# Attention in tiles of 32 queries by four key ranges, scored as eight array tiles, with VectorE taking masked copies and transposes in turn

## The chip, the cores and the metric

The kernel runs on one core of one Trainium2 chip. The metric is the device time of one execution in microseconds (us). The kernel before was run three times; its median is 3581.3 us, and the runs lie between 3577.77 and 3589.04 us. One more execution was profiled, and all rows below come from that one.

## The reference, cut to what matters

There are N = 4096 nodes with 512 features, and a symmetric 4096 x 4096 adjacency matrix of 0 and 1 that is sparse and has ones on its diagonal. All data are float32. Layer 0 is masked attention in 8 heads of 64 dimensions; layer 1 sums at most 64 neighbours of each node and applies two linear maps.

```python
h = jnp.maximum(_layernorm(x, axis=-1), 0.0)
# layer 0, per head: q from h, k = x2, vv = v, 64 dimensions each
scores = jnp.einsum('hnd,hmd->hnm', q, k)
scores = jnp.where(adj > 0, scores, NEG_FILL)
attn = jax.nn.softmax(scores, axis=-1)
out = jnp.einsum('hnm,hmd->hnd', attn, vv)
x = x + out
# layer 1: h again by layernorm and relu
keep = Ab & (jnp.cumsum(Ab.astype(jnp.int32), axis=1) <= neibor_num)
nb_mean = keep @ h / jnp.maximum(cnt, 1.0)
x = x + leaky_relu(h @ W_line.T + b_line) + leaky_relu(nb_mean @ W_nb.T + b_nb)
```

## The kernel before

The program has four stages, one after the other: `attention_inputs` (layer norm, transposed queries to memory as `q_scr`, the first masks), `attention`, `linear` and `neighbours`. The change is in `attention` and in what is prepared for it.

A step of `attention` is 256 queries of one head, as two blocks `b` of 128; there are 16 steps to a head and 128 steps in all. TensorE makes the scores of a block as `ps` (L414): 128 queries are the weights, 512 keys stream through, and each chunk takes two matmuls. The weights `q_st` hold the query split into a high and a low part, and the 128 rows of `k_st` hold the 64 dimensions of the key twice, again high and low, in a format that streams in one pass; GpSimd makes these splits (L656, L658 for the queries, L136 and L138 for the keys of the next head, which go through memory as `k_scr`). VectorE takes 1024 keys at a time out of `ps`, adds the mask and keeps the running maximum in `cmax` (L741). When a block's four pieces are there it reduces `cmax` to `nmax` (L498), one number per query and so per partition, and ScalarE takes the exponential with `nmax` as its bias and sums the rows into `rsum` (L537).

The product with the values needs the probabilities turned, with the keys on the partitions. Half of the keys (`prt`) is turned by TensorE (L435, 32 transposes of 128x128 in a step) and copied from `pt` to `pt_sb` by ScalarE (L546). The other half (`prx`) is turned by VectorE in blocks of 32x32 (L505), which leaves the blocks on the wrong partitions; SyncE moves them by DMA into `ptx`, 16 transfers in a step (`move_quadrants`). The value product (L452, L455) streams 256 queries through two column tiles of the array, one fed from `ptx` and one from `pt_sb`, in four bursts a step. Two small matmuls add the two tiles (L422), and ScalarE divides (L562).

All engines follow one order, written out in slots: `step_at(p, i, lag)` says which step is due in slot `i` for work that lags by `lag` slots. A group of 32 slots, two steps, is one pass of a hardware loop. Exponentials lag the scores by 9 slots (`X_LAG`), TensorE's transposes by 24 (`T_LAG`), the value product by 35 (`V_LAG`). During the first head the adjacency matrix is loaded by GpSimd (`weights<-in_adj`), converted to masks by VectorE (L159) and stored for later heads (`mask_scr`).

A wait that is followed by `passed(...)` is carried by an instruction of the engine's sequencer; other waits are carried by the working instruction itself.

Of the kernel before, what the change touches and what calls it, by code (L numbers as in the profile page):

```python
# [14 lines left out]
P = 128  # L15
# [7 lines left out]
CW = 512  # L23
CPB = N // CW
CPS = RB * CPB
# [3 lines left out]
UPS = N // ROWS  # L29
PIECES = 4  # L30
PW = N // PIECES
QUADS = P // 32
XPIECES = PIECES // 2
QW = XPIECES * PW // QUADS
TG = 2
TGS = N // 2 // P // TG
TRING = 8
BURSTS = 4
BK = N // 2 // P // BURSTS
QPP = QUADS // XPIECES  # L40
X_DONE = 16 * QPP * QUADS
# [19 lines left out]
KC = 8  # L61
KL = 4
CPL = CPB // KL
KW = N // KC
assert UPS == CPS and KC == CPB == SPH // 2 and KL == 4 and BURSTS in (2, 4)
# [8 lines left out]
def passed(eng, sem):  # L74


    eng.sem_inc(sem, 1)  # L77


def build(nc, x, adj, x2t, v, wnb_t, bnb, wline_t, bline, out):  # L80
# [5 lines left out]
    k_scr = nc.dram_tensor("k_scr", (H - 1, P, N), FR).ap()  # L86
    with ExitStack() as kernel_ctx:
# [3 lines left out]
        with ExitStack() as ctx:  # L91
# [3 lines left out]
            with ExitStack() as phase:  # L95
# [3 lines left out]
                attention(nc, phase, common, adj, x2t, v, q_scr, mask_scr, k_scr, att_scr, layer_1)  # L99
# [8 lines left out]
def shared_tensors(nc, ctx, weights):  # L108
# [9 lines left out]
    c.k_st = sb("k_st", [P, N], FR)  # L118
    c.v_st = sb("v_st", [P, NB, DH], F32)
# [5 lines left out]
    c.fold = sb("fold", [P, P], F32)  # L125
    c.s_ident = sem("s_ident")

    c.s_khi, c.s_ksplit = (sem(f"s_{n}") for n in ("khi", "ksplit"))
# [4 lines left out]
def split_keys(pool, c, dst, raw, n):  # L133


    pool.tensor_copy(dst, raw).then_inc(c.s_khi, 1)  # L136
    pool.wait_ge(c.s_khi, n + 1)
    pool.tensor_tensor(dst[DH:], raw[DH:], dst[DH:].bitcast(F32), ALU.subtract).then_inc(c.s_ksplit, 1)  # L138


class MaskSteps:
# [8 lines left out]
    def load(self, pool, adj, t, k):  # L150

        pool.dma_start(self.c.adj_raw[:, k % 2, :], adj[bass.ds(t * P, P), :]).then_inc(self.s_adj[k % 2], 16)

    def convert(self, dve, p, k, b):

        cols = slice(b * (N // 2), (b + 1) * (N // 2))
        dve.wait_ge(self.s_adj[k % 2], 16 * (MPP // 2 * p + k // 2 + 1))
# [12 lines left out]
def attention_inputs(nc, ctx, c, x, adj, x2t, v, q_scr, mask_scr):  # L170
# [8 lines left out]
    XB = NB // LG  # L179
# [10 lines left out]
    k_raw = sb("k_raw0", [P, N], F32)  # L190
# [6 lines left out]
    LK = 2  # L197
    s_k0 = [sem(f"s_k0{g}") for g in range(LK)]
    s_v0 = sem("s_v0")
# [11 lines left out]
    with nc.Block() as block:  # L211
        @block.sync
        def _(sp):
            rows = x.rearrange("(g t p) c -> g p t c", g=LG, p=P)
            for g in range(LG):
                sp.dma_start(xs[:, g * XB:(g + 1) * XB, :], rows[g]).then_inc(s_x[g], 16)
# [11 lines left out]
        def _(dve):  # L228
            for t in range(NB):
                if t % XB == 0:  # L230
                    dve.wait_ge(s_x[t // XB], 16)
# [958 lines left out]
```

## Time and profile before

| what | value |
|---|---|
| median of 3 runs | 3581.3 us (3577.77 to 3589.04) |
| profiled execution: its own time / its span | 3579.14 us / 3577.3 us |
| TensorE matmul busy (L414, L435, L452 and L455 among others) | 3303.3 us, 92% of the span |
| VectorE busy | 2573.0 us, 72% |
| ScalarE busy | 2157.0 us, 60% |
| GpSimd busy | 426.0 us, 12% |
| granted TensorE clock, mean | 0.97 of full |
| first score matmul / last write of `att_sb` | 121.05 us / 2817.99 us |

Busy shares are means over stages with different limits. The span is the time from the first to the last instruction of the profiled execution; the own time is what the run was timed at.

### The profile page before, as it was taken

How to read it: one execution, taken by the hardware profiler on the slowest of the kernel's cores; microseconds unless marked ns; L12 is line 12 of the kernel's file. 1: busy time of each engine (PE TensorE's matmuls, PEld its weight loads, DVE VectorE, ACT ScalarE, POOL GpSimd, SP SyncE). 2: the span in 40 equal slices, each digit the busy share in tenths (PEclk: the TensorE clock that was granted, in tenths of full speed). 3: DMA queues.
4: the chain of work that ended last, by engine and by line, in shares of the span. 5: the costliest groups of instructions: out<-in, count | busy, mean ns of one | idle time of the engine just before them, and what ended most of it. 6: DMA issues, size and time to landing. Idle time of an engine off the chain costs nothing. (4 is left out here: it accounts for less than half of the span.)

```text
span 3577.3 us, 66205 instructions
## 1 busy us (share of the span) xinstructions
PE 3303.3 (92%) x19712; PEld 2275.4 (64%) x19712; DVE 2573.0 (72%) x4024; ACT 2157.0 (60%) x3892; POOL 426.0 (12%) x684
## 2 busy tenths in 40 slices
PE   1688889999999999999999999999999899699999
PEld 1455556666666666666666666666666444388887
DVE  3566667776777677677767767776777466699996
ACT  2455556776777677667767766776677422355553
POOL 2111111111111111111111111111000000000000
PEclk9789999999999999999999999999999899899999
DMA  8999998889889888888898898888887434377775
GB/s 220 241 262 261 267 273 244 236 244 248 236 238 242 231 244 236 239 234 242 237 250 238 237 254 225 232 240 236 224 226 212 105 104 117 104 184 182 181 176 129
DMA packets 407340, 780.92 MB, mean 218 GB/s; under 512 B 217312, under 2 KB 258272, under 8 KB 369888
## 3 DMA queue, kind: packets, MB, share of 16 engines
q1 hardware_dynamic: 377872, 658.18, 67.5%
q0 software_dynamic: 28928, 118.51, 13.1%
q10 hardware_dynamic: 464, 3.15, 0.3%
q8 instruction: 57, 0.93, 0.1%
q14 instruction: 19, 0.16, 0.0%
HBM read 429.39 MB, written 81.79 MB: 143 GB/s over the span
## 5 line engine op out<-in xcount | busy, mean ns | idle before, releaser
L414 PE MATMUL ps<-k_st,q_st 128*128 128x512 f32 x4096 | 1361.0, 434 | 106.9 <-DVE cmax L741 33.8
L546 ACT ACTIVATE pt_sb<-pt 128x512 f32<-128x512 f32 x1024 | 605.8, 592 | 877.2 <-PE pt L435 877.0
L452 PE MATMUL po<-ptx,v_st 128*64 128x256 f32 x4096 | 1011.7, 391 | 32.9 <-DMA ptx<-prx 28.0
L455 PE MATMUL po<-pt_sb,v_st 128*64 128x256 f32 x4096 | 1011.9, 391 | 0.0
L741 DVE CUSTOM_DVE_ANT_0 prx<-ps,mask 128x1024 f32<-128x1024 f32 x512 | 627.0, 1225 | 394.5 <-PE ps L414 363.8
L414 PEld LDWEIGHTS ps<-k_st,q_st 128*128 128x128 f32 x4096 | 666.0, 193 | 358.3 <-issue 173.5
L741 DVE CUSTOM_DVE_ANT_0 prt<-ps,mask 128x1024 f32<-128x1024 f32 x512 | 617.3, 1206 | 290.8 <-PE ps L414 280.6
L452 PEld LDWEIGHTS po<-ptx,v_st 128*64 128x64 f32 x4096 | 526.5, 138 | 448.6 <-issue 226.6
L505 DVE STREAM_TRANSPOSE prx<-prx 128x1024 f32<-128x1024 f32 x512 | 635.0, 1240 | 2.4 <-ACT prx L537 2.4
L435 PE MATMUL pt<-ident,prt 128*128 128x128 f32 x4096 | 622.9, 275 | 0.0
L537 ACT ACTIVATE prx<-prx,nmax 128x1024 f32<-128x1024 f32 x512 | 586.9, 1146 | 18.1 <-DVE nmax L498 18.1
L435 PEld LDWEIGHTS pt<-ident,prt 128*128 128x128 f32 x4096 | 512.5, 143 | 127.1 <-issue 4.6
L537 ACT ACTIVATE prt<-prt,nmax 128x1024 f32<-128x1024 f32 x512 | 588.0, 1148 | 0.0
L455 PEld LDWEIGHTS po<-pt_sb,v_st 128*64 128x64 f32 x4096 | 527.7, 139 | 0.0
L1146 PE MATMUL p_o<-y_hi,keep_t 128*128 128x512 f32 x1024 | 399.7, 390 | 29.3 <-ACT keep_t L1105 29.3
L1146 PE MATMUL p_o<-y_lo,keep_t 128*128 128x512 f32 x1024 | 399.5, 390 | 0.0
L1060 DVE TENSOR_TENSOR_SCAN keep<-edge 128x4096 bf16<-128x4096 bf16 x32 | 278.1, 8692 | 29.5 <-DMA turned<-keep 11.0
L1105 ACT ACTIVATE keep_t<-turned 128x1024 fp32r<-128x1024 bf16 x128 | 136.1, 1063 | 220.2 <-PE p_o L1146 209.9
L1146 PEld LDWEIGHTS p_o<-y_hi,keep_t 128*128 128x128 f32 x1024 | 192.7, 188 | 70.3 <-ACT keep_t L1105 30.2
L656 POOL CAST q_st<-q_raw 128x256 fp32r<-128x256 f32 x128 | 51.4, 402 | 1532.4 <-DMA q_raw<-q_scr 1258.7
L958 PE MATMUL pl<-weights,ht 128*128 128x512 f32 x512 | 228.4, 600 | 0.0
L1146 PEld LDWEIGHTS p_o<-y_lo,keep_t 128*128 128x128 f32 x1024 | 192.9, 188 | 39.8
(78 smaller groups left out, 1845.9 us busy)
## 6 DMA issues: line engine op xcount, KB each, us to landing
ptx<-prx SPq DMA_DIRECT2D x2048, 128.0 KB, 2.9
mask<-mask_scr SPq DMA_DIRECT2D x225, 1024.0 KB, 5.7
weights<-in_adj POOLq DMA_DIRECT2D x32, 1024.0 KB, 11.7
mask_scr<-mask SPq DMA_DIRECT2D x64, 512.0 KB, 11.6
weights<-mask_scr POOLq DMA_DIRECT2D x32, 1024.0 KB, 6.5
q_raw<-q_scr SPq DMA_DIRECT2D x256, 64.0 KB, 4.7
k_raw<-in_x2t POOLq DMA_DIRECT2D x112, 128.0 KB, 3.8
k_scr<-k_part POOLq DMA_DIRECT2D x56, 256.0 KB, 4.3
```

The lines of the kernel that those rows point to most:

```text
L414: last = pe.matmul(ps[:, i // 2 % 2, i % 2 * CW:(i % 2 + 1) * CW], q_st[:, a, half, b * P:(b + 1) * P], c.k_st[:, ck * CW:(ck + 1) * CW], ...
L435: last = pe.matmul(pt[:, g % 2, m, b * P:(b + 1) * P], prt[a][:, b, key:key + P], c.ident[:, :], is_transpose=True, start=True, stop=True)
L452: pe.matmul(po[0:DH, a, 0:ROWS], c.v_st[:, 2 * BK * w + m, :], ptx[:, a, :, :, 32 * x:32 * x + 32].rearrange("p r b n -> p b r n"), start= ...
L455: last = pe.matmul(po[DH:P, a, 0:ROWS], c.v_st[:, 2 * BK * w + BK + m, :], pt_sb[:, (GPB * w + m // TG) % TRING, m % TG, :], start=x == 0, ...
L505: dve.transpose(probabilities(a, b, piece), probabilities(a, b, piece)).then_inc(s_xt, 1)
L537: act.activation(probabilities(a, b, piece), probabilities(a, b, piece), ACT.Exp, bias=nmax[:, a, b:b + 1], accum_out=rsum[:, a, b, piece: ...
L546: act.activation(pt_sb[:, g % TRING], pt[:, g % 2], ACT.Copy).then_inc(s_pt, 1)
L741: return dve.tensor_tensor_reduce(out=out, in0=scores, in1=mask, scale=1.0, scalar=LOWEST, op0=ALU.add, op1=ALU.max, accum_out=top)
L958: last = pe.matmul(dst[:, b, :], ht[:, b, k, :], weights[:, n, k, :], start=k == 0, stop=k == KB - 1)
L1060: dve.tensor_tensor_scan(keep[:, b, :], edge[b][:, :], edge[b][:, :], -float(KEEP), ALU.add, ALU.min).then_inc(s_seen, 1)
L1105: act.activation(keep_t[:, g % 2], turned[:, g * G:(g + 1) * G, :], ACT.Copy).then_inc(s_kt, 1)
L1146: last = pe.matmul(p_o[:, i, :], keep_t[:, g % 2, m, :], y[:, G * g + m, :], start=(g == 0 and m == 0 and s == 0), stop=(g == NG - 1 and m ...
```

## The change

A step is still 256 queries of one head, but it is cut into 8 tiles of 32 queries, and two tiles make a cycle, so that there are 4 cycles to a step and 512 in all. On a tile the partitions hold 32 queries four times, once for each range of 1024 keys. The scores of a tile come from eight matmuls, each with 64 rows of weights and 32 columns: two row tiles (the two halves of a range, written to two banks of `ps`) by four column tiles (the ranges). They are plain float32, so that the splits of queries and keys are gone; a head's keys and values are loaded straight into one of two buffers, `k_st[e]` and `v_st[e]`.

A query's maximum now lies on four partitions. VectorE keeps a tile's maxima in a column of `cmax`; TensorE turns the two columns of a cycle (two transposing matmuls into `ps`, semaphore `s_col`), VectorE takes the maximum over the ranges into `top` (`s_max`), TensorE spreads `top` back over the partitions (four matmuls into `spread`), and ScalarE copies that to `nmax`, the bias of the exponentials. The sums of the ranges are added by a matmul with `ones`, from `dsum`, which GpSimd makes.

After the exponential VectorE turns 768 of a tile's 1024 columns in blocks of 32x32, and the layout is such that the blocks land where the value product reads them: `move_quadrants` is gone with its transfers. TensorE turns the other 256 columns, 16 transposes of 128x128 in a step in place of 32. The masks are loaded and stored in the new layout, the adjacency in four transfers in place of one, and `linear` and `neighbours` read masks in four pieces.

```diff
-CW = 512
-CPB = N // CW
-CPS = RB * CPB
+RANGES = 4
+QT = P // RANGES
+TW = N // RANGES
+KW = TW // 2
+TILES = ROWS // QT
+TPB = TILES // RB
+CYCLES = TILES // 2
...
-X_LAG = CPB + 1
-T_LAG = 3 * CPB
-V_LAG = T_LAG + 11
-V_STEP = CPS // BURSTS
-GPB = TGS // BURSTS
-DEN_LAG = T_LAG + 2
-O_LAG = V_LAG + V_STEP * (BURSTS - 1) + 3
-FOLD_LAG = O_LAG + 2
-ATT_LAG = O_LAG + 4
-TAIL = ATT_LAG - CPS + 1
+BK = BLOCKS // BURSTS
+T_LAG = 2
+V_LAG = CYCLES + 1
+O_LAG = V_LAG + BURSTS
+ATT_LAG = O_LAG + 1
...
+        for a in range(RANGES):
+            pool.dma_start(self.c.adj_raw[QT * a:QT * a + QT, k % 2, :].rearrange("i (j c) -> i j c", c=TW),
+                           adj[bass.ds(t * P, P), a * TW:(a + 1) * TW].rearrange("(j i) c -> i j c", i=QT))\
+                .then_inc(self.s_adj[k % 2], 16)
...
-            for q in range(KC):
-                if q % (KC // LK) == 0:
-                    pool.wait_ge(s_k0[q * LK // KC], 32)
-                if q > 0:
-                    pool.wait_ge(c.s_ksplit, q)
-                cols = slice(q * KW, (q + 1) * KW)
-                split_keys(pool, c, c.k_st[:, cols], k_raw[:, cols], q)
...
+            def scores(n, s, a, j, m, e):
+
+                ge(pe, s_msk, n - 1)
+                passed(pe, s_pe_passed)
+                for r in range(RANGES):
+                    for half in range(2):
+                        dims = slice(half * DH, (half + 1) * DH)
+                        last = pe.matmul(ps[QT * r:QT * r + QT, m, half, :], q_st[dims, a, QT * j:QT * j + QT],
+                                         c.k_st[e][dims, r, :], start=True, stop=True)
+                last.then_inc(s_qk, 1)
...
+                u, _, _, _, before = cycle_at(p, k, 1)
+                if before:
+                    pe.wait_ge(s_max, u + 1)
+                    ge(pe, s_nmax, u)
+                    passed(pe, s_pe_passed)
+                    for r in range(RANGES):
+                        last = pe.matmul(spread[QT * r:QT * r + QT, 0:2], top[:, (k - 1) % 2, :],
+                                         c.ident[0:DH, 0:2], start=True, stop=True)
+                    last.then_inc(s_spread, 1)
                 if there:
-                    pe.wait_ge(s_o, 2 * p + q + 1)
+                    scores(2 * n + 1, s, a, 2 * w + 1, 1, e)
...
+                u, s, a, w, turning = cycle_at(p, k, T_LAG)
+                if turning:
+                    pe.wait_ge(s_exp, 2 * u + 2)
+                    ge(pe, s_pt, u)
...
+                    for x in range(0, BK, 2):
+                        for half in range(2):
+                            if w < BURSTS - 1:
+                                col = QT * (BK * w + x + half)
+                                moving = pr[a][:, :, col:col + QT]
+                            else:
+                                y, r = divmod(x + half, RANGES)
+                                moving = pt_sb[:, a, :, y, QT * r:QT * r + QT]
+                            last = pe.matmul(po[half * DH:(half + 1) * DH, a, 0:ROWS], values[:, BK * w + x + half, :],
+                                             moving, start=w == 0 and x == 0, stop=w == BURSTS - 1 and x == BK - 2)
                     last.then_inc(s_pv, 1)
+                n, _, _, _, there = cycle_at(p, k, 0)
+                if there:
+                    pe.wait_ge(s_msk, 2 * n + 2)
+                    ge(pe, s_nmax, n)
+                    passed(pe, s_pe_passed)
+                    for half in range(2):
+                        dims = slice(half * DH, (half + 1) * DH)
+                        last = pe.matmul(ps[0:2, 1, half, 0:DH], cmax[dims, k % 2, :], c.ident[dims, dims],
+                                         start=True, stop=True)
+                    last.then_inc(s_col, 1)
...
+                u, _, _, v, before = cycle_at(p, k, 1)
+                for m in range(2):
+                    j = 2 * w + m
+                    if there:
+                        dve.wait_ge(s_qk, 2 * n + m + 1)
+                        passed(dve, s_dve_passed)
+                        masked(dve, pr[a][:, j, :], ps[:, m, :, :].rearrange("p h c -> p (h c)"),
+                               mask[RB * a + b][:, j % TPB * TW:(j % TPB + 1) * TW], cmax[:, k % 2, m:m + 1])\
+                            .then_inc(s_msk, 1)
+                    if before:
+                        old = pr[(k - 1) // CYCLES % 2][:, 2 * v + m, 0:XW]
+                        dve.wait_ge(s_exp, 2 * u + m + 1)
+                        dve.transpose(old, old).then_inc(s_xt, 1)
+                u, s, a, w, done = cycle_at(p, k, O_LAG)
+                if done and w == 0:
+                    dve.wait_ge(s_fold, s + 1)
+                    dve.reciprocal(rden[:, a, :], po[:, a, 0:ROWS].rearrange("p (b n) -> p b n", n=P)[:, :, DH])\
+                        .then_inc(s_rden, 1)
...
+                    dve.wait_ge(s_col, n + 1)
+                    ge(dve, s_spread, n - 1)
+                    dve.tensor_reduce(top[0:2, k % 2, :], ps[0:2, 1, :, 0:DH].rearrange("t h (g i) -> t i h g", i=QT),
+                                      AX.XY, ALU.max, negate=True).then_inc(s_max, 1)
+                t = PRE_MASKS + k // 2
+                if converting and (not isinstance(p, int) or MPP * p + t < NB):
+                    if not isinstance(p, int) or MPP * p + t >= MPP:
+                        dve.wait_ge(s_msk, TPB * (MPP * (p - 1) + t + 1))
+                    masks.convert(dve, p, t, k % 2)
...
+                u, s, a, w, before = cycle_at(p, k, 1)
+                if before:
+                    act.wait_ge(s_spread, u + 1)
+                    act.activation(nmax[:, (k - 1) % 2, :], spread[:, 0:2], ACT.Copy).then_inc(s_nmax, 1)
+                    act.wait_ge(s_nmax, u + 1)
+                    if w == 0:
+                        ge(act, s_d, s - 1)
+                    for m in range(2):
+                        j = 2 * w + m
+                        act.activation(pr[a][:, j, :], pr[a][:, j, :], ACT.Exp, bias=nmax[:, (k - 1) % 2, m:m + 1],
+                                       accum_out=rsum[:, a, j:j + 1]).then_inc(s_exp, 1)
...
-            def move_quadrants(p, a, piece):
-
-                sp.wait_ge(s_xt, 8 * p + 4 * a + 2 + piece + 1)
-                passed(sp, s_sp_passed)
-                if piece == 0:
-                    ge(sp, s_pv, 2 * BURSTS * p + BURSTS * a - BURSTS)
-                for quad in range(piece * QPP, (piece + 1) * QPP):
-                    for r in range(QUADS):
-                        sp.dma_start(ptx[32 * quad:32 * quad + 32, a, r, :, :],
-                                     prx[a][32 * r:32 * r + 32, quad, :, :])\
-                            .then_inc(s_xld[a][piece], 16)
...
+                pool.tensor_tensor(dsum[:, a, :, :], c.delta[:, :].unsqueeze(1).to_broadcast([P, TILES, QT]),
+                                   rsum[:, a, :].unsqueeze(2).to_broadcast([P, TILES, QT]), ALU.mult).then_inc(s_d, 1)
...
+    by_range = v.reshape(RANGES, TW, H, DH)
+    x = by_range[:, :XW].reshape(RANGES, XB, QT, H, DH).transpose(3, 0, 2, 1, 4).reshape(H, P, XB, DH)
+    t = by_range[:, XW:].reshape(RANGES, TB, P, H, DH).transpose(3, 2, 1, 0, 4).reshape(H, P, TB * RANGES, DH)
+    return np.concatenate([x, t], axis=2)
```

The order of work on TensorE. Before, a quarter of a step stands like this (`ps<-k_st,q_st` are scores, `pt<-ident,prt` transposes, `po<-...` the value product; `s_msk` is VectorE's masked copy, `s_pt` ScalarE's copy of `pt`):

```order
L414 MATMUL ps<-k_st,q_st 128x512 [waits s_msk]
L414 MATMUL ps<-k_st,q_st 128x512
L71 REGISTER_ALU
L435 MATMUL pt<-ident,prt 128x128 [waits s_pt]
L435 MATMUL pt<-ident,prt 128x128 x3
L414 MATMUL ps<-k_st,q_st 128x512 x2
L452 MATMUL po<-ptx,v_st 64x256 [waits s_pt]
L455 MATMUL po<-pt_sb,v_st 64x256
```

In the changed kernel a cycle of the loop over pairs of steps stands like this (`s_masked` is the masked copy, `s_max` the reduced maximum, `s_exp` the exponentials; line numbers are those of the changed kernel):

```order
L60 ISA
L370 MATMUL ps<-k_st,q_st 32x512 [waits s_masked]
L370 MATMUL ps<-k_st,q_st 32x512 x7
L389 MATMUL spread<-ident,top 32x2 [waits s_max,s_nmax]
L389 MATMUL spread<-ident,top 32x2 x3
L370 MATMUL ps<-k_st,q_st 32x512 [waits s_masked]
L370 MATMUL ps<-k_st,q_st 32x512 x7
L411 MATMUL pt<-ident,pr 128x128 [waits s_pt,s_exp]
L411 MATMUL pt<-ident,pr 128x128 x3
L435 MATMUL po<-pr,v_st 64x256 x8
L440 REGISTER_ALU
L445 MATMUL ps<-ident,cmax 2x64 [waits s_masked,s_nmax]
```

The spreading of the cycle before stands between the two tiles of scores, and the turning of this cycle's maxima stands at the end and waits for the masked copy of the second tile.

The order of work on VectorE. Before, half a block (`prx,cmax<-ps,mask` and `prt,cmax<-ps,mask` are masked copies out of `ps`, each with the read of its maximum behind it; `s_x_moved` is the transfer into `ptx`, `s_t` TensorE's transposes):

```order
L490 REGISTER_ALU [waits s_t]
L741 ISA prt,cmax<-ps,mask 128x1024 [waits s_qk]
L741 ISA cmax 128x1
L504 REGISTER_ALU
L505 STREAM_TRANSPOSE prx<-prx 128x2x512 [waits s_exp_x]
L490 REGISTER_ALU [waits s_t]
L741 ISA prt,cmax<-ps,mask 128x1024 [waits s_qk]
L741 ISA cmax 128x1
L497 REGISTER_ALU
L498 TENSOR_REDUCE nmax<-cmax 128x1 [waits s_msk]
```

In the changed kernel, one cycle (the two transposes belong to the cycle before; `s_columns` is the turning of the maxima by TensorE, `s_spread` the spreading of the cycle before):

```order
L486 ISA
L689 ISA pr,cmax<-ps,mask 128x1024 [waits s_qk]
L689 ISA cmax 128x1
L494 STREAM_TRANSPOSE pr<-pr 128x768 [waits s_exp]
L486 REGISTER_ALU
L689 ISA pr,cmax<-ps,mask 128x1024 [waits s_qk]
L689 ISA cmax 128x1
L494 STREAM_TRANSPOSE pr<-pr 128x768 [waits s_exp]
L501 REGISTER_ALU
L503 TENSOR_REDUCE top<-ps 2x32 [waits s_spread,s_columns]
```

A transpose now stands behind every masked copy, and each waits for the exponential of the same place one cycle earlier. Every cycle ends with a reduction that the next exponentials wait for.

## Rows read from the trace of the kernel before

**Rows 1.** Busy time by stage; each engine's instructions in brackets, clock, DMA, GB/s.

```profile
0.00:121.00 121.00, 27.91 (x128) 21.44 (x128) 37.83 (x94) 34.93 (x51) 20.58 (x33) 0.87 0.78 212
121.00:518.00 397.00, 324.02 (x1924) 215.14 (x1924) 269.56 (x438) 212.67 (x403) 66.13 (x103) 0.90 1.02 268
518.00:2818.00 2300.00, 2241.41 (x14972) 1543.82 (x14972) 1663.26 (x2692) 1587.05 (x3053) 321.83 (x514) 0.99 0.86 234
2818.00:3577.00 759.00, 710.00 (x2688) 494.98 (x2688) 602.40 (x800) 322.31 (x385) 17.42 (x34) 0.97 0.57 145
```

**Rows 2.** Timeline of TensorE, one quarter of a step: start, length, operation.

```profile
1506.37 0.73 PE L414 MATMUL ps<-k_st,q_st 128*128 128x512 f32 x2
1506.94 0.60 PE L435 MATMUL pt<-ident,prt 128*128 128x128 f32 x4
1507.30 1.17 PE L414 MATMUL ps<-k_st,q_st 128*128 128x512 f32 x4
...
1509.30 0.43 PE L452 MATMUL po<-ptx,v_st 128*64 128x256 f32 x1
1509.31 0.43 PE L455 MATMUL po<-pt_sb,v_st 128*64 128x256 f32 x1
1509.57 0.38 PE L452 MATMUL po<-ptx,v_st 128*64 128x256 f32 x1
...
1510.87 0.38 PE L452 MATMUL po<-ptx,v_st 128*64 128x256 f32 x1
...
1511.18 0.50 PE L414 MATMUL ps<-k_st,q_st 128*128 128x512 f32 x1
```

**Rows 3.** Timeline of TensorE's weight loads, start of the same burst.

```profile
1509.30 0.13 PEld L452 LDWEIGHTS po<-ptx,v_st 128*64 128x64 f32 x1 [0.36 <-issue]
...
1509.36 0.14 PEld L452 LDWEIGHTS po<-ptx,v_st 128*64 128x64 f32 x1
```

**Rows 4.** Timeline of VectorE, the same step.

```profile
1504.53 1.24 DVE L505 STREAM_TRANSPOSE prx<-prx 128x1024 f32<-128x1024 f32 x1
1505.69 1.19 DVE L741 CUSTOM_DVE_ANT_0 prt<-ps,mask 128x1024 f32<-128x1024 f32 x1
1506.81 0.08 DVE L741 DVE_READ_ACCUMULATOR2_ANT cmax<- 128x1 f32 x1
```

**Rows 5.** Timeline of ScalarE, the same step.

```profile
1505.25 1.16 ACT L537 ACTIVATE prt<-prt,nmax 128x1024 f32<-128x1024 f32 x1
1506.29 0.21 ACT L537 ACTIVATION_READ_ACCUMULATOR prt<-prt,nmax 128x1 f32 x1
```

**Rows 6.** Groups of instructions by shape: busy us, mean ns, idle before.

```profile
L498 DVE TENSOR_REDUCE nmax<-cmax 128x1 f32<-128x4 f32 x256 | 40.2, 157 | 8.9
L422 PE MATMUL po<-fold,o_sb 128*128 128x64 f32 x512 | 71.6, 262 | 0.7 <-ACT o_sb L555 0.7
L562 ACT ACTIVATE att_sb<-po,rden 128x64 f32<-128x64 f32 x256 | 66.3, 318 | 0.7 <-PE po L422 0.7
L159 DVE TENSOR_SCALAR mask<-weights 128x2048 bf16<-128x2048 bf16 x64 | 44.0, 688 | 50.1 <-DMA weights<-in_adj 37.3 <-issue 12.8
```

**Rows 7.** Timeline of GpSimd where TensorE waits for a query.

```profile
1537.76 0.72 POOL L658 TENSOR_TENSOR q_st<-q_raw,q_st 128x256 fp32r<-128x256 f32 x1
```

**Rows 8.** Timeline of TensorE at the same place.

```profile
1538.61 0.72 PE L414 MATMUL ps<-k_st,q_st 128*128 128x512 f32 x2 [2.95 <-POOL q_st L658]
```

**Rows 9.** Timeline of all engines in `linear`.

```profile
2842.50 7.03 PE L958 MATMUL pl<-weights,ht 128*128 128x512 f32 x16
...
2847.34 0.15 DVE L885 TENSOR_SCALAR ln<-mv 128x1 f32<-128x1 f32 x1
...
2847.53 0.20 ACT L915 ACTIVATE ln<-ln 128x1 f32<-128x1 f32 x1 [4.66 <-DVE ln L885]
```

**Rows 10.** Timeline of TensorE at one step's small matmuls.

```profile
1501.72 0.56 PE L422 MATMUL po<-fold,o_sb 128*128 128x64 f32 x4
```

**Rows 11.** DMA issues: count, KB each, median us to landing.

```profile
ptx<-prx SPq DMA_DIRECT2D x2048, 128.0 KB, 2.9
...
weights<-in_adj POOLq DMA_DIRECT2D x32, 1024.0 KB, 11.7
...
weights<-mask_scr POOLq DMA_DIRECT2D x32, 1024.0 KB, 6.5
```

More of the change, by code:

```diff
@@ L438, in slot @@
                 for w in range(BURSTS):
-                    q, a, there = step_at(p, i, V_LAG + V_STEP * w)
-                    if not there:
+                    _, s, a, first, adding = cycle_at(p, k, V_LAG + w)
+                    if not adding or first:
                         continue
+                    own = head is None or k >= V_LAG + w
                     if w == 0:
-                        ge(pe, s_att, 2 * p + q - 1)
-                        for piece in range(XPIECES):
-                            pe.wait_ge(s_xld[a][piece], X_DONE * p + X_DONE * ((q - a) // 2 + 1))
@@ L473, in _, with whole_head @@
-            for i in range(TAIL):
-                slot(PAIRS, i)
+                for k in range(CPP):
+                    cycle(p, k, 0)
+            def whole_head(h, e, loaded):
+                for k in range(CPP):
+                    cycle(SPH // 2 * h, k, e, head=loaded)
+                with pe.Fori(1, SPH // 2) as j:
+                    for k in range(CPP):
+                        cycle(SPH // 2 * h + j, k, e)
+            whole_head(1, 1, 1)
+            with pe.Fori(1, H // 2) as g:
+                whole_head(2 * g, 0, g)
+                whole_head(2 * g + 1, 1, g + 1)
@@ L476, in _, with cycle @@
+            for k in range(TAIL):
+                cycle(PAIRS, k, 1)
         @block.vector
         def _(dve):
-            def slot(p, i, converting=False):
-                n, a, k, there = score(p, i)
-                if there and i % 2 == 1:
-                    b, piece = k // CPB, k % CPB // 2
-                    if piece == 0 and converting:
+            def cycle(p, k, converting=False):
+                n, s, a, w, there = cycle_at(p, k, 0)
+                if there:
+                    b = w // 2
+                    if w % 2 == 0 and converting:
@@ L530, in _ @@
[L530 to L531 removed]
+                for k in range(CPP):
+                    cycle(p, k)
+            for k in range(TAIL):
+                cycle(PAIRS, k)
         @block.scalar
         def _(act):
[L535 to L538 removed]
@@ L564, in slot @@
                     last.then_inc(s_att, 1)
-            slots(act, slot)
+            cycles(act, cycle)
         @block.sync
@@ new lines, in first_head, with whole_head @@
+            def first_head(j, count=MPP):
+                for k in range(count):
+                    if k == 0 and (not isinstance(j, int) or j > 1):
+                        sums(2 * j - 3, 1)
+                    if k == 2:
+                        sums(2 * j - 2, 0)
+                    adjacency(MPP * (j - 1) + PRE_MASKS + 2 + k, PRE_MASKS + k)
+            def whole_head(h, following=None):
+                for half in range(2):
+                    with pool.Fori(half * SPH // 4, (half + 1) * SPH // 4) as j:
+                        for a in range(2):
+                            sums(SPH * h + 2 * j + a, a)
+                    if half == 0 and following is not None:
+                        load_head(h + 1, following)
```

469 lines of the change are left out of this document (168 added, 301 removed).

## The prediction

> **What bounds the kernel now.** I read the stages first, then the timeline of TensorE inside one step, then those of VectorE and ScalarE. By stage [rows 1]: 121 us before the first score, 397 us for the first head of attention (16 steps, 24.8 us each), 2300 us for the other seven (112 steps, 20.5 us each), 759 us for the linear and neighbour stages. Attention is 2697 us. In the seven heads TensorE is busy for 2241 of 2300 us at a granted clock of 0.99, VectorE for 1663, ScalarE for 1587: TensorE sets the pace. In the first head TensorE has 324 of 397 us, and the DMA share is 1.02 against 0.86 later, so transfers hold that head back. In the timeline [rows 2] a quarter of a step runs from 1506.37 to 1511.18, 4.81 us, without a hole: scores and transposes 2.93 us, then eight pairs of value passes, 0.217 apart (six distances from 1509.57 to 1510.87; the first is 0.05 longer). Nothing in that order waits for a maximum; the exponentials come a quarter or more after it.
>
> **The change part by part.** The matrix work of a step hardly changes. Before, 32 one-pass score matmuls of 512 columns; now 64, float32, which take two passes each, on eight tiles. A float32 pass of 512 columns takes 7.03/16 = 0.44 us [rows 9]. If all eight tiles run side by side, a tile of 32 queries costs 0.88 us and about 0.07 for starting eight of them (the two column tiles of the value product start 0.01 apart [rows 2]): 0.95 us, 1.90 a cycle. The value product stays at eight pairs, 1.73 us. Transposes fall from eight to four, at 0.09 us each (1506.94 to 1507.30 for four). New are spreading and turning the maxima, 0.35 and 0.15 us. Changes of tile shape: from the first value pass to the next score is 1.88 us for 1.73 of passes, so 0.15 for a change; there are now three a cycle in place of two, 0.45 us. The small sums, 0.56 a step [rows 10], are 0.14 a cycle. TensorE's own cycle is thus 1.90 + 1.73 + 0.36 + 0.50 + 0.45 + 0.14 = 5.1 us, against 4.81 + 0.14 = 4.95 for a quarter before.
>
> Here a rule of the Trainium skill speaks to the change. TensorEngine Tiling (Array Packing), Key Properties, says that changing the tiling mode drains the engine while tiles within one mode work in parallel. The 0.15 us agrees; without a drain the sum of TensorE would be 4.6.
>
> More than that sum counts a **closed loop** that was not there before. In a cycle VectorE does masked copy 0, old transpose 0, masked copy 1, old transpose 1, reduction, in that order; old transpose 0 needs the exponential that needs the maximum that needs the last reduction. From one masked copy 1 to the next nothing can be skipped:
> - masked copy 1: 1.12 us to the next instruction (1505.69 to 1506.81 [rows 4]);
> - old transpose 1: 1024 columns take 1.16 to the next instruction (1504.53 to 1505.69); 768 take between 0.87, three quarters, and 0.91, if 0.15 of it is fixed as in VectorE's smallest operations [rows 9]; I take 0.89;
> - reduction: 0.157 for 4 elements a partition [rows 6] and 124 more at 1.1 ns: 0.30;
> - VectorE to TensorE: 0.13 where the wait sits in the sequencer (1538.48 to 1538.61 [rows 7, 8]), 0.04 where it sits in the instruction (2847.49 to 2847.53 [rows 9]); this one sits in the sequencer, 0.13;
> - spreading: not in the trace. One small matmul takes 0.26 [rows 6], the lower end; two runs of four small passes in a row take 1.12 [rows 10], the upper. The four go to four tiles with a quarter of the weights, so I stay near the lower end: 0.35;
> - to ScalarE 0.04, copy of two columns 0.21 (0.20 for one column [rows 9], 0.318 for 64 [rows 6]), to itself 0.04;
> - exponential 0 with its sum: 1505.25 to 1506.50, 1.25 [rows 5]; to VectorE 0.04;
> - old transpose 0: 0.89. Then masked copy 1 again.
>
> The sum is 1.12 + 0.89 + 0.30 + 0.13 + 0.35 + 0.04 + 0.21 + 0.04 + 1.25 + 0.04 + 0.89 = 5.26 us. The lower ends give 4.99 (0.87 twice, 0.04 for the hop, 0.27 for spreading, 0.20, and 0.03 for each other hop), the upper ends 6.2, nearly all by spreading. Two things come on top. Once in four cycles the reciprocal stands before the reduction, 0.16, or 0.04 a cycle. And TensorE must be back for turning the maxima: it has 5.1 us of work, of which the spreading can't start before the reduction, and in one cycle of four the small sums make it 0.4 longer, so it comes late there; I add 0.10. That gives **5.40 us a cycle**, 21.6 a step. Behind the late masked copies wait TensorE's turning of maxima and so its next scores; ScalarE (two exponentials, a copy, about 3.2 us a cycle) and GpSimd wait for nobody.
>
> What is hidden: the mask conversion of the first head, 0.69 us a cycle [rows 6], fits between reduction and old transpose 0, a gap of 0.13 + 0.35 + 0.29 + 1.29 = 2.06 us that otherwise holds masked copy 0 alone (1.12); without that cover its 64 would cost 44 us. The end of ptx's 2048 transfers [rows 11], a third of the first head's load, lets that head run at the pace of the others: 16 x 21.6 = 346 us for 397. The adjacency in four transfers takes four issues on GpSimd, which is idle for over 80% of these stages [rows 1]; its data, 11.7 us to landing, has three cycles (16 us). The reload of keys and values between heads is now a second buffer; the 2.95 us wait for a query [rows 8], once in each of seven heads, goes. All of that lies inside the 512 cycles. The stages outside keep their 121 and 759 us: a query's split (0.72 [rows 7] and its first half) goes once, and masks for the neighbours, 6.5 us to landing [rows 11], come in four pieces within a slot of about 15 us.
>
> The sum: 121 + 512 x 5.40 (2765) + 20 for the seven cycles that drain (value bursts of 1.7 and little else, and the last copies) + 759 = 3665 us of span; own time was 1.8 over the span, and 2 below the median: **3667 us**, 2.4% slower. No change in time would need (2697 - 20)/512 = 5.23 us a cycle.
>
> **The rivals.**
> *The loop closes sooner: faster.* The place is the way from the reduction to the exponential, the price each tenth of a microsecond there, 51 us in all. For it: most of its hops were never in this trace in one piece, and the lower ends give 4.99. TensorE's own 5.1 then holds it, or a little less. Against: every end must be near its lower. It decides from 5.23 down; at 5.1 the time is 3513, from 4.95 to 5.20 it is 3436 to 3565.
> *The same*, within 0.3% (11 us, about what runs of this kernel tell from no change): a loop of 5.21 to 5.25, 3570 to 3592.
> *TensorE can't feed eight tiles.* A cycle has 128 passes and weight loads where a quarter had 64; the closest spacing in the rows is 0.36 us for four transposes and their loads, 0.045 each. At that spacing a cycle is 5.8 us, 3872; with 1.4 us a tile where I have 0.95 the spreading waits for it and the loop is 5.85, the same. For it: only two tiles side by side were seen, and never two row tiles. Against: two column tiles cost nothing [rows 2]. Range 3790 to 4150.
> *Tiles of one row group run one after another.* Four in turn make a tile of 32 queries 3.5 us and a cycle of 10: about 6000. The row speaks against: the second weights of the first column tile load at 1509.36 [rows 3], while the passes that began at 1509.30 and 1509.31 over the same rows still run [rows 2]. The Trainium skill, TensorE: Matmul & The Clock Gate, Part 3: Packing small matmuls (The mechanism), says that a weight load overlaps with matmuls in flight only where the row group differs. By that rule these loads would stand in line as just worked out; the trace disagrees at 128 rows, and no run here yet shows 64.
>
> **How the numbers follow.** Forecast, 5.25 to 5.65 a cycle, 3590 to 3795: 0.44. Loop sooner: 0.34. Same: 0.07. Feeding: 0.13. One after another: 0.02. So faster 0.34, same 0.07, slower 0.59. The range of 8 in 10 reaches into both neighbours: 3450 to 4000 leaves out the fastest of the second case and the far half of the slow ones.
>
> **What would show it.** Right: TensorE idle before the spreading (released by VectorE's reduction) and VectorE idle before old transpose 0 (released by the exponential), cycles of 5.25 to 5.65, eight passes starting within 0.1 us. A score tile above 1.2 us would show the third rival; a cycle under 5.2 with VectorE never idle the first. Wrong too if the first head waits for its adjacency or if the clock granted in attention falls below 0.95.

## The result, and the profile after

The changed kernel takes 3668.57 us (median of 4 runs, 3664.55 to 3674.88), 1.0251 times the kernel before (95% interval 1.0219 to 1.0283). The profiled execution has a span of 3667.2 us. Its stages answer to [rows 1]; the bounds are its own, since attention begins earlier (columns: stretch, its length, busy time and count of TensorE, weight loads, VectorE, ScalarE, GpSimd, granted clock, DMA share, GB/s):

```profile
0.00:105.00 105.00, 28.79 (x136) 22.38 (x144) 37.94 (x95) 33.65 (x50) 13.24 (x35) 0.87 0.83 232
105.00:455.00 350.00, 315.60 (x4112) 152.71 (x4096) 314.94 (x517) 202.90 (x420) 70.09 (x126) 0.98 0.86 208
455.00:2900.00 2445.00, 2270.83 (x29680) 1134.74 (x29680) 1977.95 (x3254) 1450.12 (x3037) 80.46 (x131) 1.00 0.32 109
2900.00:3667.00 767.00, 711.61 (x2688) 495.22 (x2688) 602.20 (x800) 324.77 (x386) 70.85 (x130) 0.96 0.64 144
```

Seven heads went from 2300 to 2445 us, the first from 397 to 350. Where TensorE had a hole of 59 us in those seven heads, it now has 174, and VectorE and ScalarE are further from full than TensorE. No engine is the bound. What is can be followed in the timelines of one cycle; columns as in [rows 2]. VectorE:

```profile
1517.57 1.18 DVE L689 CUSTOM_DVE_ANT_0 pr<-ps,mask 128x1024 f32<-128x1024 f32 x1
1518.68 0.08 DVE L689 DVE_READ_ACCUMULATOR2_ANT cmax<- 128x1 f32 x1
1518.68 0.97 DVE L494 STREAM_TRANSPOSE pr<-pr 128x768 f32<-128x768 f32 x1
1519.58 0.24 DVE L503 TENSOR_REDUCE top<-ps 2x32 f32<-2x128 f32 x1
1520.51 1.23 DVE L689 CUSTOM_DVE_ANT_0 pr<-ps,mask 128x1024 f32<-128x1024 f32 x1 [0.69 <-PE ps L370]
...
1521.92 0.98 DVE L494 STREAM_TRANSPOSE pr<-pr 128x768 f32<-128x768 f32 x1 [0.18 <-ACT pr L542]
1522.83 1.19 DVE L689 CUSTOM_DVE_ANT_0 pr<-ps,mask 128x1024 f32<-128x1024 f32 x1
```

ScalarE in the same cycle:

```profile
1520.45 0.17 ACT L536 ACTIVATE nmax<-spread 128x2 f32<-128x2 f32 x1 [2.20 <-PE spread L389]
1520.65 1.15 ACT L542 ACTIVATE pr<-pr,nmax 128x1024 f32<-128x1024 f32 x1
1521.71 0.19 ACT L542 ACTIVATION_READ_ACCUMULATOR pr<-pr,nmax 128x1 f32 x1
```

TensorE in the same cycle:

```profile
1518.91 0.28 PE L445 MATMUL ps<-ident,cmax 64*2 64x64 f32 x4 [0.40 <-DVE cmax L689]
1519.17 1.09 PE L370 MATMUL ps<-k_st,q_st 64*32 64x512 f32 x16
1520.02 0.25 PE L389 MATMUL spread<-ident,top 64*32 64x2 f32 x7
1520.11 0.62 PE L370 MATMUL ps<-k_st,q_st 64*32 64x512 f32 x2
1520.12 0.17 PE L389 MATMUL spread<-ident,top 64*32 64x2 f32 x1
1520.13 1.18 PE L370 MATMUL ps<-k_st,q_st 64*32 64x512 f32 x14
1521.24 0.66 PE L411 MATMUL pt<-ident,pr 128*128 128x128 f32 x4
1521.83 1.95 PE L435 MATMUL po<-pt_sb,v_st 128*64 128x256 f32 x16
1524.17 0.28 PE L445 MATMUL ps<-ident,cmax 64*2 64x64 f32 x4 [0.40 <-DVE cmax L689]
```

Read them as one ring. The masked copy of the second tile starts at 1517.57; behind it stand the old transpose (1518.68) and the reduction (1519.58, ended 1519.82). TensorE spreads from 1520.02 to 1520.29, ScalarE copies at 1520.45 and begins the exponential at 1520.65; its sum is there at 1521.90, VectorE's old transpose begins 0.02 later, and the next masked copy of a second tile at 1522.83. From 1517.57 to 1522.83 are 5.26 us, and no piece of it waits for anything off the ring. TensorE ends its own round 0.40 us early and stands until VectorE's second masked copy is there. Its sixteen passes of a tile are two rounds of eight: cut at 1519.23, the timeline has the eight of the first.

```profile
1519.17 0.66 PE L370 MATMUL ps<-k_st,q_st 64*32 64x512 f32 x8
```

The waits between 455 and 2600 us (us in total, times, longest), a stretch of 395 cycles, say the same of most of them: TensorE stands before turning the maxima in 293, and VectorE before the old transpose in all. "Issue" is time in which an engine waited for nothing that the profile shows.

```profile
PE ps L445 <- DVE cmax L689: 117.0, 293, 0.4
...
DVE pr L494 <- ACT pr L542: 74.8, 395, 0.3
...
PE ps L370 <- issue: 33.9, 52, 6.5
```

Attention begins and ends with these rows of TensorE and ScalarE, so that 104.7 us lie before it and 767.1 behind it:

```profile
104.72 3.67 PE L370 MATMUL ps<-k_st,q_st 64*32 64x512 f32 x32 [9.43 <-DMA q_st<-q_scr]
```

```profile
2899.53 0.52 ACT L555 ACTIVATE att_sb<-po,rden 128x64 f32<-128x64 f32 x2 [1.35 <-DVE rden L498]
```

The mean cycle follows from the spreading's matmuls, eight to a cycle (min, median and max duration in ns, first and last start): (2885.5 - 111.0) / 511 = 5.43 us.

```profile
L389 PE MATMUL spread<-ident,top x4096: 161/167/209, 111.0 to 2885.5; 64*32 64x2 f32 x196
```

### The profile page after: what moved, and what is told of

It is laid out like the page before. It is cut to its first block and busy times, and to the rows that moved or that the text cites. A ratio compares the mean times of both kernels' runs of the same rounds, so it can differ in the third digit from the quotient of the medians.

```text
span 3667.2 us, 97102 instructions
## 1 busy us (share of the span) xinstructions
PE 3326.8 (91%) x36608; PEld 1805.0 (49%) x36608; DVE 2933.0 (80%) x4665; ACT 2011.4 (55%) x3892; POOL 234.6 (6%) x422
## 5 line engine op out<-in xcount | busy, mean ns | idle before, releaser
L689 DVE CUSTOM_DVE_ANT_0 pr<-ps,mask 128x1024 f32<-128x1024 f32 x1024 | 1233.8, 1205 | 392.0 <-PE ps L370 386.8
L542 ACT ACTIVATE pr<-pr,nmax 128x1024 f32<-128x1024 f32 x1024 | 1168.3, 1142 | 21.3
L370 PE MATMUL ps<-k_st,q_st 64*32 64x512 f32 x16384 | 1116.3, 603 | 51.5 <-issue 40.4
L494 DVE STREAM_TRANSPOSE pr<-pr 128x768 f32<-128x768 f32 x1024 | 999.3, 976 | 99.5 <-ACT pr L542 99.2
L435 PE MATMUL po<-pr,v_st 128*64 128x256 f32 x6144 | 747.6, 385 | 2.3 <-issue 2.3
L435 PEld LDWEIGHTS po<-pr,v_st 128*64 128x64 f32 x6144 | 407.0, 136 | 233.4 <-issue 66.9
L411 PE MATMUL pt<-ident,pr 128*128 128x128 f32 x2048 | 334.1, 286 | 0.0
L370 PEld LDWEIGHTS ps<-k_st,q_st 64*32 64x32 f32 x16384 | 277.1, 105 | 110.8 <-issue 70.0
L549 ACT ACTIVATE pt_sb<-pt 128x512 f32<-128x512 f32 x512 | 294.3, 575 | 3.0 <-PE pt L411 3.0
L435 PE MATMUL po<-pt_sb,v_st 128*64 128x256 f32 x2048 | 250.1, 386 | 0.1
```

What stands on the lines that cost most here:

```text
L370: last = pe.matmul(ps[QT * r:QT * r + QT, m, half, :], q_st[dims, a, QT * j:QT * j + QT], c.k_st[e][dims, r, :], start=True, stop=True)
L411: last = pe.matmul(pt[:, m, y, :], pr[a][:, 2 * w + m, XW + y * P:XW + (y + 1) * P], c.ident[:, :], is_transpose=True, start=True, stop=True)
L435: last = pe.matmul(po[half * DH:(half + 1) * DH, a, 0:ROWS], values[:, BK * w + x + half, :], moving, start=w == 0 and x == 0, stop=w == B ...
L494: dve.transpose(old, old).then_inc(s_xt, 1)
L542: act.activation(pr[a][:, j, :], pr[a][:, j, :], ACT.Exp, bias=nmax[:, (k - 1) % 2, m:m + 1], accum_out=rsum[:, a, j:j + 1]).then_inc(s_ex ...
L549: act.activation(pt_sb[:, a, 2 * w:2 * w + 2, :, :], pt[:, :, :, :], ACT.Copy).then_inc(s_pt, 1)
```

## The experiments

The theory is the closed loop: a cycle lasts as long as its ring over VectorE, TensorE and ScalarE. The rivals are that TensorE cannot take the work of eight tiles faster, and that VectorE's own work with its waits sets the pace. Cycles below are worked out as above. Ratios are to the kernel before as it was run beside each experiment; its median moved between 3579.5 and 3589.5 us from one series to another, so that differences of 20 or 30 us are read from the cycles in the traces too.

**Another order on VectorE.** The same instructions; both masked copies first, the reduction between the old transposes.

```diff
+                def turn(m, u=u, v=v):
+                    old = pr[(k - 1) // CYCLES % 2][:, 2 * v + m, 0:XW]
+                    dve.wait_ge(s_exp, 2 * u + m + 1)
+                    dve.transpose(old, old).then_inc(s_xt, 1)
...
                             .then_inc(s_msk, 1)
-                    if before:
-                        old = pr[(k - 1) // CYCLES % 2][:, 2 * v + m, 0:XW]
-                        dve.wait_ge(s_exp, 2 * u + m + 1)
-                        dve.transpose(old, old).then_inc(s_xt, 1)
+                if before:
+                    turn(0)
...
                                       AX.XY, ALU.max, negate=True).then_inc(s_max, 1)
+                if before:
+                    turn(1)
```

> VectorE takes both masked copies of a cycle, then old transpose 0, the reduction, old transpose 1. The same instructions, but the closed loop loses both of the masked copy and one transpose: it runs from old transpose 0 over the reduction, the spreading, the copy and exponential 0 back to old transpose 0, about 3.3 us in place of 5.27. Closed loop: a cycle falls to TensorE's own work, 5.43 less the 0.31 us that it idles before the turning of the maxima, about 5.1 us: 3470 to 3545 us, faster than the kernel before too. TensorE's feeding as the bound (rival): its work is the same, so 3650 to 3690. VectorE as the bound through its waits (rival): as many waits as before, 3600 to 3690.

Measured: 3414.46 us, 0.9528 times the kernel before (0.9499 to 0.9558), 254 us less than the changed kernel and faster than both. The cycle is (2627.0 - 112.3) / 511 = 4.92 us. Attention after the first head, columns as above; then VectorE over one cycle:

```profile
432.00:2641.00 2209.00, 2194.78 (x29688) 1119.61 (x29684) 1974.75 (x3255) 1449.50 (x3036) 80.46 (x131) 1.00 0.35 121
```

```profile
1509.78 0.28 DVE L506 TENSOR_REDUCE top<-ps 2x32 f32<-2x128 f32 x1 [0.25 <-PE ps L445]
1509.98 0.95 DVE L486 STREAM_TRANSPOSE pr<-pr 128x768 f32<-128x768 f32 x1
1510.89 1.23 DVE L694 CUSTOM_DVE_ANT_0 pr<-ps,mask 128x1024 f32<-128x1024 f32 x1
...
1512.04 1.22 DVE L694 CUSTOM_DVE_ANT_0 pr<-ps,mask 128x1024 f32<-128x1024 f32 x1
...
1513.19 0.97 DVE L486 STREAM_TRANSPOSE pr<-pr 128x768 f32<-128x768 f32 x1
1514.41 0.28 DVE L506 TENSOR_REDUCE top<-ps 2x32 f32<-2x128 f32 x1 [0.24 <-PE ps L445]
```

VectorE no longer waits for an exponential; it waits 0.25 us for TensorE's turning, and TensorE is busy for 2195 of 2209 us. From reduction to reduction are 4.63 us. Both rivals said no change, and both fall. The gain is larger than expected (4.92 for 5.1), because TensorE's own round was shorter than worked out.

**The copy on ScalarE twice.** One more hop's worth of work on an engine with time to spare.

```diff
+                    act.activation(again[:, (k - 1) % 2, :], spread[:, 0:2], ACT.Copy)
                     act.activation(nmax[:, (k - 1) % 2, :], spread[:, 0:2], ACT.Copy).then_inc(s_nmax, 1)
```

> ScalarE, busy for little more than half of attention, makes the copy of the spread maxima twice, first into a tile nobody reads. Closed loop: the copy is one of its hops, so each cycle grows by the copy's 0.17 to 0.21 us, 512 of them 88 to 108 us: 3755 to 3777. TensorE's feeding as the bound (rival): ScalarE has 2 us of spare time a cycle, so within 15 us of 3668.

Measured: 3695.28 us (1.0307 times the kernel before, 1.0276 to 1.0337), 27 us more than the changed kernel where 88 to 108 were expected, and a cycle of (2909.7 - 111.8) / 511 = 5.475, 0.045 more. The price was wrong. ScalarE's timeline:

```profile
1511.32 0.17 ACT L537 ACTIVATE again<-spread 128x2 f32<-128x2 f32 x1 [9.52 <-PE spread L390]
1511.39 0.17 ACT L538 ACTIVATE nmax<-spread 128x2 f32<-128x2 f32 x1
1511.59 1.15 ACT L544 ACTIVATE pr<-pr,nmax 128x1024 f32<-128x1024 f32 x1
```

The second copy starts 0.07 us after the first: side by side they lengthen the hop by 0.07 and not by 0.17. Those 0.07 us are in the cycle: of the eight cycles in the loop's body, three have a median of 5.26 to 5.27 in the changed kernel (all eight are below), and these stand at 5.33 here. As 27 us are little, the next run makes the hop longer by more.

**The copy twice, in a chain.** The second copy reads the first one's tile and waits for it.

```diff
+                    act.activation(again[:, (k - 1) % 2, :], spread[:, 0:2], ACT.Copy).then_inc(s_again, 1)
+                    act.wait_ge(s_again, u + 1)
-                    act.activation(nmax[:, (k - 1) % 2, :], spread[:, 0:2], ACT.Copy).then_inc(s_nmax, 1)
+                    act.activation(nmax[:, (k - 1) % 2, :], again[:, (k - 1) % 2, :], ACT.Copy).then_inc(s_nmax, 1)
```

> The changed kernel with the copy of the spread maxima made twice in a chain: the second copy reads the first one's tile and waits for its end. The earlier copy made twice side by side added 0.066 us to that hop by the timeline (the second starts 0.07 after the first) and 0.044 to a cycle. Closed loop: here the hop grows by a whole copy and a wait, 0.17 + 0.03 = 0.20 us; of each eight cycles two, those with the small sums, have some TensorE lateness that hides up to 0.2 of it, so 0.15 to 0.20 a cycle on average: 3745 to 3775. TensorE's feeding or VectorE's work as the bound (rivals): within 15 us of 3668, since ScalarE has about 2 us to spare.

Measured: 3762.18 us (1.048, 1.0462 to 1.0497), 94 us more than the changed kernel, or 0.18 a cycle. The hop, from the first copy to the second:

```profile
1507.20 0.17 ACT L538 ACTIVATE again<-spread 128x2 f32<-128x2 f32 x1 [2.21 <-PE spread L391]
1507.40 0.20 ACT L540 ACTIVATE nmax<-again 128x2 f32<-128x2 f32 x1
1507.64 1.15 ACT L546 ACTIVATE pr<-pr,nmax 128x1024 f32<-128x1024 f32 x1
```

From the first copy to the exponential are 0.44 us, where the changed kernel takes 0.20 (1520.45 to 1520.65). Of these 0.24 us, 0.19 are found in the mean cycle, (2982.2 - 112.3) / 511 = 5.616, although ScalarE stood idle for 2.21 us just before. The three shortest places of the loop's body go from 5.26 to 5.50 and have all of the 0.24; the two cycles after the small sums hide most of it (0.02 and 0.06 more). Of the theories only the ring gives that. The profile is of the slowest of five runs, 3782.45 us; its attention has no more than these 0.19 a cycle over the changed kernel's.

**Half of the value product.** Four pairs of passes in a burst in place of eight; the other keys' values are left out of the result.

```diff
-                    for x in range(0, BK, 2):
+                    for x in range(0, BK, 4):
...
-                                             moving, start=w == 0 and x == 0, stop=w == BURSTS - 1 and x == BK - 2)
+                                             moving, start=w == 0 and x == 0, stop=w == BURSTS - 1 and x == BK - 4)
```

> Half of the value product is left out (four pairs of passes a cycle in place of eight), which takes about 0.9 us of TensorE's work out of every cycle. Closed loop: only the lateness of TensorE goes, 0.1 to 0.16 us a cycle, which then stands at 5.27 to 5.33: 3585 to 3620. TensorE's feeding as the bound (rival): a cycle falls by 0.6 to 0.9 us: 3200 to 3360.

Measured: 3648.07 us (1.0174, 1.0144 to 1.0204): 0.87 us of TensorE's work less in every cycle bring 20 us; the cycle is (2864.3 - 111.4) / 511 = 5.39, 0.04 less. The work came back as waiting; the wait answering to the 117.0 us above, over the same stretch:

```profile
PE ps L445 <- DVE cmax L689: 409.1, 393, 1.4
```

TensorE's feeding as the bound is excluded (3200 to 3360). But the closed loop had 3585 to 3620, since I took all that is over 5.26 us for TensorE's lateness behind its own work, and it isn't: see below.

**The worst order on VectorE.** Each old transpose ahead of the masked copy, so that the ring holds both copies and, behind the second, the turning.

```diff
                 for m in range(2):
                     j = 2 * w + m
+                    if before:
+                        old = pr[(k - 1) // CYCLES % 2][:, 2 * v + m, 0:XW]
+                        dve.wait_ge(s_exp, 2 * u + m + 1)
+                        dve.transpose(old, old).then_inc(s_xt, 1)
                     if there:
                         dve.wait_ge(s_qk, 2 * n + m + 1)
...
-                    if before:
-                        old = pr[(k - 1) // CYCLES % 2][:, 2 * v + m, 0:XW]
-                        dve.wait_ge(s_exp, 2 * u + m + 1)
-                        dve.transpose(old, old).then_inc(s_xt, 1)
```

> The changed kernel with VectorE's order in a cycle turned round: old transpose 0, masked copy 0, old transpose 1, masked copy 1, reduction. The same instructions on every engine. Closed loop: it now holds both masked copies, and the reduction comes right behind the second one and its turning by TensorE. From the hops of the changed kernel's trace: reduction to its end 0.24, to the spreading 0.21, spreading 0.27, to the copy 0.16, copy 0.17, to exponential 0 0.03, exponential with its sum 1.24, to the transpose 0.03, transpose 0 0.90, masked copy 0 1.12, transpose 1 0.90, masked copy 1 and turning up to the reduction 1.69: 6.96 us a cycle, with loop turns 7.0: 4430 to 4500 us. TensorE's feeding or VectorE's work as the bound (rivals): the same work, so 3640 to 3700.

Measured: 4820.38 us (1.3431, 1.3409 to 1.3453): the same instructions, 31% over the changed kernel, and a cycle of (4027.6 - 112.1) / 511 = 7.66 where 7.0 was expected. Attention after the first head, then TensorE and VectorE over one cycle:

```profile
670.00:4000.00 3330.00, 2499.70 (x28634) 1222.21 (x28636) 1914.68 (x3143) 1409.75 (x2927) 77.41 (x126) 0.90 0.23 78
```

```profile
2001.03 2.05 PE L370 MATMUL ps<-k_st,q_st 64*32 64x512 f32 x13
...
2007.09 0.28 PE L445 MATMUL ps<-ident,cmax 64*2 64x64 f32 x4 [0.83 <-DVE cmax L689]
2007.35 1.09 PE L370 MATMUL ps<-k_st,q_st 64*32 64x512 f32 x16
2008.20 0.20 PE L389 MATMUL spread<-ident,top 64*32 64x2 f32 x2
...
2008.30 1.19 PE L370 MATMUL ps<-k_st,q_st 64*32 64x512 f32 x13
```

```profile
2005.74 1.19 DVE L689 CUSTOM_DVE_ANT_0 pr<-ps,mask 128x1024 f32<-128x1024 f32 x1
...
2007.41 0.28 DVE L503 TENSOR_REDUCE top<-ps 2x32 f32<-2x128 f32 x1 [0.47 <-PE ps L445]
2010.18 0.98 DVE L488 STREAM_TRANSPOSE pr<-pr 128x768 f32<-128x768 f32 x1 [2.49 <-ACT pr L542]
...
2013.10 1.19 DVE L689 CUSTOM_DVE_ANT_0 pr<-ps,mask 128x1024 f32<-128x1024 f32 x1
```

The ring holds, and two prices were missing. The reduction ends at 2007.69 and the spreading begins at 2008.20, 0.51 and not 0.21 later, because the next tile's scores (2007.35) stand ahead of it on TensorE and are now in the ring. And its granted clock is 0.90, where it was 1.00: at times it falls to the lower of its two levels (0.50 of full from 2002 to 2004 us, behind a wait of 2.41 us), and the thirteen passes at 2001.03 take 2.05 us in place of 1.19. The first gives 7.26, and this cycle shows 7.36. The rest, up to 7.66, goes with the clock. Of the 453 cycles between 540 and 4020 us, the 248 that had the full clock throughout have a mean of 7.32, about the 7.26 and the turn of the loop; the 108 with a mean clock below 0.8 have 8.35. It is so within one place of the loop's body too: the fifth has a median of 7.28 at full clock and of 8.90 around 0.62.

**The kernel before with small transfers.** Only 32 of 512 columns are moved into ptx, the others stay zero: GpSimd clears ptx once, before the first transfer, which waits for it.

```diff
-                        sp.dma_start(ptx[32 * quad:32 * quad + 32, a, r, :, :],
-                                     prx[a][32 * r:32 * r + 32, quad, :, :])\
+                        sp.dma_start(ptx[32 * quad:32 * quad + 32, a, r, :, 0:32],
+                                     prx[a][32 * r:32 * r + 32, quad, :, 0:32])\
...
+            pool.memset(ptx[:, :, :, :, :], 0.0).then_inc(s_clear, 1)
```

> The kernel before with 32 of the 512 columns in each of its 2048 transfers into ptx, so that the other columns of ptx stay zero: the change's end of these transfers alone. If transfers hold the first head back: its 397 us fall to those of the others without their stalls, 315 to 340, and nothing else moves: 3500 to 3530. If another thing of the first head holds it back (the conversion of masks on VectorE, the loads of the adjacency themselves): 3560 to 3590.

Measured: 3532.2 us (0.9849, 0.9819 to 0.9879). The first head takes 349 us in place of 397, at a DMA share of 0.85 in place of 1.02; the other seven keep their 2300.

```profile
121.00:470.00 349.00, 309.36 (x1924) 208.87 (x1923) 272.81 (x436) 212.92 (x404) 70.75 (x102) 0.95 0.85 219
```

So the transfers held the first head back by 48 us. It ends at 349, not at 315 to 340: the other heads take 2300 / 7 = 329 each, so something else in that head costs some 20 us more, and what it is stays open.

**The faster order without fold.** The halves of the value product are not added.

```diff
-                        pe.matmul(po[:, a, b * P:b * P + DH], o_sb[:, a, b * P:(b + 1) * P], c.fold[:, :],
-                                  start=True, stop=True)
...
```

> The faster order (both masked copies, old transpose 0, reduction, old transpose 1) with the two matmuls with fold left out of every step, so that the two halves of the value product are not added; the two with ones stay. It asks what sets the pace once the closed loop is open. In that kernel's trace three cycles of four take 4.63 us and the one with the small sums 5.52 (0.89 more, 0.45 of it the two with fold). TensorE's own work: 0.45 us a step go, 128 steps, 57 us: 3345 to 3370. VectorE's work or the closed loop still (rivals): 3405 to 3420.

Measured: 3357.05 us (0.9358, 0.9336 to 0.938), 57 us less than the faster order, a cycle of (2574.5 - 111.7) / 511 = 4.82. The two matmuls take 0.45 us of a step, 57 us in 128 steps: with the ring open all of TensorE's work counts, which it didn't in the changed kernel. The faster order is TensorE-bound.

## Why the prediction came out as it did

The forecast was 3667 and the time is 3668.57. The mechanism, a ring that sets the cycle while no engine is full, is shown by the experiments. That the sum comes within 2 us is luck: its terms missed by up to 16 us, in both directions. It also names the 2 us by which the profiled run lay below the median and doesn't add them; with them it is 3669. The lower ends of the ring add up to 5.01, not 4.99, which changes nothing.

| term | predicted | measured |
|---|---|---|
| up to the first score | 121 | 104.7 |
| 512 cycles | 512 x 5.40 = 2765 | 512 x 5.43 = 2780 |
| draining | 20 | 15 |
| linear and neighbours | 759 | 767 |
| span | 3665 | 3667 |

*The ring*, hop by hop, from the timelines above:

| hop | predicted | measured |
|---|---|---|
| masked copy 1 to old transpose 1 | 1.12 | 1.11 |
| old transpose 1 | 0.89 | 0.90 |
| reduction | 0.30 | 0.24 |
| to TensorE | 0.13 | 0.20 |
| spreading | 0.35 | 0.27 |
| to ScalarE | 0.04 | 0.16 |
| copy and on to itself | 0.25 | 0.20 |
| exponential with its sum, and on | 1.29 | 1.27 |
| old transpose 0 | 0.89 | 0.91 |
| sum | 5.26 | 5.26 |

The large terms are right within 0.02, and the small ones are not. From the shown end of the spreading to ScalarE's copy are 0.16 us, where I took 0.04 from a row between VectorE and ScalarE, and the hop to TensorE is longer by 0.07; the spreading is shorter by 0.08, the reduction by 0.06, the copy by 0.05. That these cancel to the hundredth is luck. The Trainium skill, Perfetto Trace Analysis, Tensor Engine Instruction (MATMUL, LD_WEIGHTS), says that the end shown for a matmul is computed from its size and the delay of SBUF, and that PSUM acknowledges the write only after it. The rows above agree: VectorE's reader starts 0.25 behind the shown end of a tile's scores (1520.26 to 1520.51) and 0.04 behind that of the turning (2007.37 to 2007.41 in the worst order). So a hop behind TensorE has to be taken from a row behind the same kind of matmul.

*What comes on top.* I put 0.04 for the reciprocal and 0.10 for TensorE's lateness behind the small sums, 0.14. Measured are 0.17, and more than half of it has another cause. The loop's body holds eight cycles. With the starts of the reductions between 540 and 2880 us sorted by their place in it, the medians are 5.26 to 5.27 in three places; 5.40, 5.39, 5.34 and 5.45 in the four around the small sums and the reciprocal; and 5.74 in the last, where the loop turns and TensorE stands about 0.45 us at issue (the row "issue" above, which also holds stops of up to 6.5 us). The four come to (0.14 + 0.13 + 0.08 + 0.19) / 8 = 0.07 a cycle, where I had 0.14. The turn comes to (5.74 - 5.26) / 8 = 0.06, and to 0.09 with the mean of that place, 6.00, which takes the long stops in; I had put nothing there. Together they are 0.16 of the 0.17. Half of the value product fits: the lateness after the small sums goes and brings 0.04, the turn stays. That the turn costs this is read from the trace; it wasn't tried with a longer body.

*TensorE's own cycle*, 5.1, is 4.92 with the ring open: 4.63 without small sums, and 0.22 for these. Three terms were too dear. A tile of scores takes 0.85 us up to the spreading (1519.17 to 1520.02) where I had 0.95; the spreading takes 0.27 of the ring, but the next scores start 0.09 after it, where I had 0.35; and in the faster order the next scores start 0.03 after the turning, where I had 0.15. Two were too cheap. The small sums cost 0.89 a step for 0.56. The changes of tile shape, three at 0.15, show 0.15 in the faster order from value passes to the turning (1512.20 to 1514.08), 0.22 from transposes to value passes (0.58 us for four transposes), and about 0.3 from scores to transposes (the second tile's passes start at 1510.43, the transposes 1.19 later, where the first tile gives way after 0.88):

```profile
1510.43 0.63 PE L370 MATMUL ps<-k_st,q_st 64*32 64x512 f32 x4
...
1511.62 0.66 PE L411 MATMUL pt<-ident,pr 128*128 128x128 f32 x4
1512.20 1.95 PE L435 MATMUL po<-pt_sb,v_st 128*64 128x256 f32 x16
1514.08 0.22 PE L445 MATMUL ps<-ident,cmax 64*2 64x64 f32 x2
```

*The rivals.* The loop closing sooner needed 5.23 and has 5.26 in its shortest cycles. TensorE's feeding: the 16 passes of a tile with their loads take 0.85 us, no more than two passes of 0.44 [rows 9] need where eight tiles run side by side, and below the 1.2 that I set as its sign. Two experiments exclude it as the bound. Tiles of one row group one after another would take 3.5 us a tile; sixteen passes end 1.09 us after they start. The rule of the Trainium skill, TensorE: Matmul & The Clock Gate, Part 3: Packing small matmuls (The mechanism), that a weight load overlaps with matmuls in flight only where the row group differs, doesn't hold for these tiles of 64 rows and 32 columns, four to a row group: a tile's sixteen loads start from 1519.14 to 1519.25, and the first eight passes run from 1519.17 to 1519.83.

*The signs I named.* VectorE idles before the old transpose, as said. The eight passes start within 0.05 us in a cycle's first tile (1519.17 to 1519.22, the second round 0.43 after the first) and, by the median, over 0.16 in the second, behind the spreading. TensorE doesn't idle before the spreading: the next tile's scores fill that gap, and it idles before turning the maxima. The first head takes 350 us (346 forecast), and the small transfers show why it gains. The stages outside attention didn't keep their times. The first score comes 16 us sooner; 1.3 of these are the query's split, and the rest wasn't followed. The last stages take 8 more; in them ScalarE waits 31.0 us for the masks, which now come in four pieces, where it waited 13.0, but whether that makes the 8 wasn't tried.

## What to carry to other kernels

Add up the ring of waits beside the busy times: with no engine full, an engine's order decides which of its instructions lie in the ring. Here the same instructions in another order on VectorE take 254 us off, while 0.87 us a cycle less work on the fullest engine brings 20. Take each hop's price from a row behind the same pair of engines, and behind TensorE the same kind of matmul, and test a ring by lengthening one hop on an idle engine.

## What the runs showed beside it

Two small copies in a row on ScalarE cost 0.07 us more than one; with a wait between them 0.24. And an order that makes TensorE idle can cost twice: in the worst order it stood for 830 of 3330 us, its granted clock was 0.90 in the mean, and passes that lie in the ring took longer where it fell to the lower level.
